# Last attention reordered: its closing between the softmax halves, named PSUM banks, and the output bias added by VectorE

## The edit

The stages of the attention get named banks in place of a ring given out by position, and the turned heads get the upper half of the output product's bank. TensorE makes the first half of the scores of pair p+1 at the end of stage p, and the second half after the heads of pair p-1. VectorE divides the heads and applies the closing's norm between the softmax halves, and adds the closing's stream and takes its statistics after the second half. The product with the row of ones is gone from the output product; VectorE adds that bias to the stream instead, before it takes the values. The first pair's queries, first scores and softmax are made inside the end of the ternary layer, with its keys spread by eight ScalarE instructions instead of two of GpSimd. `att3_probs_turned` is `probs_turned` with the new wait for a bank; GpSimd takes the roots one step earlier in its order.

```diff
+        if self.banks:
+            return self.banks[name]
...
+            same = [k for k, n in enumerate(self.names) if self.banks[n] == self.banks[name]]
+            at = same.index(j)
+            return self._emptied(p, same[at - 1], 0 if at else 1)
...
-        att3.pro = stage([("qk", "a")], 1)
-        att3.one = stage(scores4 + [("qk", "a"), ("p00", "a"), ("p01", "a"), ("v", "v"), ("p10", "a"), ("p11", "a")], 1)
-        att3.body = stage(scores4 + [("o", "v"), ("qk", "a"), ("p00", "a"), ("p01", "a"), ("oT", "a"), ("v", "v"),
-                                   ("p10", "a"), ("p11", "a")], PAIRS - 2)
-        att3.epi = stage(scores4 + [("o", "v"), ("p00", "a"), ("p01", "a"), ("oT", "a"), ("v", "v"), ("p10", "a"),
-                                    ("p11", "a"), ("o_last", "v"), ("oT_last", "a")], 1)
+        banks3 = {"s00": 2, "s01": 3, "s10": 0, "s11": 1, "o": 4, "qk": 5, "p00": 2, "p01": 3, "v": 4, "p10": 0,
+                  "p11": 1, "o_last": 4}
+        queries1, first2, second2 = [("qk", "a")], [("s00", "v"), ("s01", "v")], [("s10", "v"), ("s11", "v")]
+        turned3 = [("p00", "a"), ("p01", "a"), ("v", "v"), ("p10", "a"), ("p11", "a")]
+        att3.pro = stage(queries1 + first2, 1, banks=banks3)
+        att3.one = stage(second2 + queries1 + turned3 + first2, 1, banks=banks3)
+        att3.body = stage([("o", "v")] + second2 + queries1 + turned3 + first2, PAIRS - 2, banks=banks3)
+        att3.epi = stage([("o", "v")] + second2 + turned3 + [("o_last", "v")], 1, banks=banks3)
...
                 turn_normed(pe, outer_turn(p))
+            att3_queries(pe, att3.pro, 0, 0)
             turn_normed(pe, tern_turn(PAIRS - 3))
             ternary(PAIRS - 2)
             turn_normed(pe, outer_turn(PAIRS - 1))
+            att3_scores(pe, att3.pro, 0, 0, 0)
             turn_normed(pe, tern_turn(PAIRS - 2))
             ternary(PAIRS - 1)
...
+            att3_queries_taken(act, att3.pro, 0)
+            act.drain()
+            for k in range(8):
+                ins = act.activation(kx[:, :, k, :], k3.rearrange("p (c k) -> p c k", c=4), ACT.Copy,
+                                     scale=headmask8[:, k:k + 1])
+            ins.then_inc(h3["spread"].sem, 2)
             store_turned(act, tern_turn(PAIRS - 3), PAIRS - 3)
             store_rounded(PAIRS - 1)
+            act.preload_act_table(ACT.Exp)
             store_turned(act, tern_turn(PAIRS - 2), PAIRS - 2)
...
             last_norm(PAIRS - 2)
+            v.tensor_copy(vx[:, :, 16:18], parity[:, None, :].to_broadcast([P, 32, 2]))
             v.drain().then_inc(inputs_used, 2 * PAIRS)
             clipped(PAIRS - 1)
+            soft_in(v, att3.pro, 0, 0, 0, None, h3)
             ternary_added(PAIRS - 1)
+            soft_in(v, att3.one, 0, 0, 1, None, h3)
             last_norm(PAIRS - 1)
...
+        def att3_scores(pe, ring, i, p, u):
+            pe.wait_ge(*h3["spread"].at(p, u + 1))
+            for half in range(2):
+                settle(pe)
+                pe.wait_ge(*att3_free(ring, i, f"s{u}{half}"))
+            settle(pe)
+            for b in range(2):
+                c = 2 * u + b
+                for g in range(2):
+                    ins = pe.matmul(bank(ring.bank(f"s{u}{g}"))[b * S:(b + 1) * S, :],
+                                    q3[g * S:(g + 1) * S, c * S:(c + 1) * S],
+                                    kx[g * S:(g + 1) * S, c, :, :].rearrange("p h k -> p (h k)"),
+                                    start=True, stop=True)
+                    if b:
+                        ins.then_inc(banks_filled, 1)
...
-            def result(ring, i, name):
-                pe.wait_ge(*ring.emptied(i, name))
-                for u in range(2):
-                    pe.matmul(ybank[:, u, :], ones[:], rows[0:1, ROWS.index("l3_bo"), :], start=True, stop=False)
-                    ins = pe.matmul(ybank[:, u, :], o3T[:, u * P:(u + 1) * P], w("l3_wo"), start=False, stop=True)
+                    ins = pe.matmul(ybank[:, u, :], o3T[:, u * P:(u + 1) * P], w("l3_wo"), start=True, stop=True)
                 ins.then_inc(y_filled, 1)
...
+            def part(ring, i, p, turn):
+                if ring is s.body:
+                    pe.wait_ge(*ring.emptied_before(i, "p11"))
+                elif ring is s.epi:
+                    pe.wait_ge(*s.body.emptied(PAIRS - 3, "p11"))
                 if ring is not s.one:
-                    result(ring, i, "oT")
-                probs_turned(pe, ring, i, p, 1, h3["exp"])
-                if ring is s.epi:
+                    heads(ring, i, p - 1, "o")
+                att3_scores(pe, ring, i, p, 1)
+                if ring is not s.one:
+                    heads_turned(ring, i, "o")
+                if ring is not s.epi:
+                    settle(pe)
+                    att3_queries(pe, ring, i, p + 1)
+                settle(pe)
+                att3_probs_turned(pe, ring, i, p, 0)
+                if ring is not s.one:
+                    result(p - 1)
+                if turn:
+                    settle(pe)
+                    turn_normed(pe, g_of(s, p) - 1)
+                settle(pe)
+                values(ring, i, p)
+                if ring is s.one:
+                    turn_normed(pe, g_of(s, p))
+                settle(pe)
+                att3_probs_turned(pe, ring, i, p, 1, inputs_used)
+                if ring is not s.epi:
+                    settle(pe)
+                    att3_scores(pe, ring, i, p + 1, 0)
+                else:
                     turn_normed(pe, g_of(s, p))
                     pe.wait_ge(*ring.emptied(i, "p11"))
-                    settle(pe)
                     heads(ring, i, p, "o_last")
-                    heads_turned(ring, i, "oT_last", "o_last")
-                    result(ring, i, "oT_last")
-            steps3(pe, part)
+                    heads_turned(ring, i, "o_last")
+                    result(p)
+
+            part(s.one, 0, 0, False)
+            part(s.body, 0, 1, False)
+            with pe.Fori(2, PAIRS - 1) as p:
+                part(s.body, p - 1, p, True)
+            part(s.epi, 0, PAIRS - 1, True)
...
             def part(ring, i, p, turn):
-                if ring is s.pro:
-                    queries(ring, i)
-                    return
-                if turn == 1:
-                    store_turned(act, g_of(s, p), before(act, p))
                 soft_exp(act, p, 0, 8.0 ** -0.5, h3)
+                if ring is not s.one:
+                    heads_taken(p - 1)
                 if ring is not s.epi:
-                    queries(ring, i)
+                    att3_queries_taken(act, ring, i)
+                store_probs(act, ring, i, 0)
                 soft_exp(act, p, 1, 8.0 ** -0.5, h3)
-                for half in range(2):
-                    act.wait_ge(banks_filled, ring.filled(i, f"p0{half}"))
-                    act.activation(pT[:, 0, 4 * half:4 * half + 4, :].rearrange("p c t -> p (c t)"),
-                                   bank(ring.bank(f"p0{half}")), ACT.Copy).then_inc(act_emptied, 1)
-                if turn == 2:
+                if turn:
                     store_turned(act, g_of(s, p) - 1, p - 2)
-                if ring is not s.one:
-                    heads_turned(ring, i, "oT")
-                for half in range(2):
-                    act.wait_ge(banks_filled, ring.filled(i, f"p1{half}"))
-                    act.activation(pT[:, 1, 4 * half:4 * half + 4, :].rearrange("p c t -> p (c t)"),
-                                   bank(ring.bank(f"p1{half}")), ACT.Copy).then_inc(act_emptied, 1)
+                if ring is s.one:
+                    store_turned(act, g_of(s, p), PAIRS - 1)
+                store_probs(act, ring, i, 1)
                 if ring is s.epi:
                     store_turned(act, g_of(s, p), p - 1)
-                    heads_turned(ring, i, "oT_last")
-            act.preload_act_table(ACT.Exp)
-            steps3(act, part)
+                    heads_taken(p)
+
+            part(s.one, 0, 0, False)
+            part(s.body, 0, 1, False)
+            with act.Fori(2, PAIRS - 1) as p:
+                part(s.body, p - 1, p, True)
+            part(s.epi, 0, PAIRS - 1, True)
...
-            def part(ring, i, p, turn):
-                if ring is s.pro:
-                    v.tensor_copy(vx[:, :, 16:18], parity[:, None, :].to_broadcast([P, 32, 2]))
-                    return
-                v.drain()
-                soft_in(v, ring, i, p, 0, None, h3)
-                if turn == 2:
-                    end3[1](v, s, p - 2)
-                soft_in(v, ring, i, p, 1, None, h3)
-                if ring is not s.one:
-                    divided(ring, i, "o")
+            def values(ring, i, p):
+                v.tensor_tensor(pair(x_all, p), pair(x_all, p), row("l3_bo"), ALU.add)
                 v.wait_ge(banks_filled, ring.filled(i, "v"))
                 v.tensor_tensor(vx[:, :, 0:16].rearrange("p g (a e) -> p g a e", a=2),
```

(170 more changed lines are left out.)

14 lines of the change are left out of this document (7 added, 7 removed).

## The program it belongs to

```python
def _L3_xattn_ref(q, k, v, Wq, bq, Wk, bk, Wv, bv, Wo, bo):
    EMBED_DIM = 128
    NUM_HEADS = 16
    HEAD_DIM = EMBED_DIM // NUM_HEADS
    ...
    scores = jnp.einsum('bhqd,bhkd->bhqk', Q, K) / jnp.sqrt(jnp.float32(D))
    ...
    probs = jax.nn.softmax(scores, axis=-1)
    out = jnp.einsum('bhqk,bhkd->bhqd', probs, V)
    out = out.transpose(0, 2, 1, 3).reshape(B, S, E)
    return out @ Wo.T + bo
...
x = x + _L3_xattn_ref(_layernorm(x, axis=-1), ctx_1024, ctx_1024, L3_xattn_Wq, L3_xattn_bq, L3_xattn_Wk, L3_xattn_bk, L3_xattn_Wv, L3_xattn_bv, L3_xattn_Wo, L3_xattn_bo)
```

## The kernel as it stood

| what | value |
|---|---|
| time, median of 3 runs | 1184.57 us (1181.39 to 1186.33) |
| the profiled execution's own time | 1184.13 us |
| its span in the profile | 1182.4 us |
| mean granted clock of TensorE | 0.945 of full speed |
| TensorE matmuls busy | 1029.9 us (87%) |
| VectorE busy | 787.7 us (67%) |
| ScalarE busy | 545.1 us (46%) |
| GpSimd busy | 243.3 us (21%) |
| last attention, first query product to its last output product | 1000.6 to about 1129 us of the span |

### Profiler output for the unedited kernel

How to read it: one execution, slowest core, us unless ns; L and a number is a source line. 1 busy time by engine, 2 the same in 40 slices (tenths; PEclk the granted TensorE clock), 3 DMA queues, 4 the chain that set the end, 5 groups by cost and what they waited for, 6 DMA issues and landing times.

```text
span 1182.4 us, 33160 instructions
## 1 busy us (share of the span) xinstructions
PE 1029.9 (87%) x12406; PEld 831.0 (70%) x12406; DVE 787.7 (67%) x1885; ACT 545.1 (46%) x1043; POOL 243.3 (21%) x255
## 2 busy tenths in 40 slices
PE   5679999988999996999899999889998886889857
PEld 5458888866777775788678877667787764567625
DVE  6576677486777776555677577487767686566457
ACT  1224344645556554334465665456565532334233
POOL 4564222122222222321100000000000122333100
PEclk9978999999999998999999999999999997888769
DMA  9200000000000000000000000000000000000001
GB/s 362 121 2 1 0 0 0 1 2 2 1 0 0 0 1 1 2 0 2 1 2 0 0 0 2 2 2 0 0 0 1 1 1 1 1 0 0 1 0 36
DMA packets 5924, 16.20 MB, mean 14 GB/s; under 512 B 729, under 2 KB 4962, under 8 KB 5218
## 3 DMA queue, kind: packets, MB, share of 16 engines
q1 hardware_dynamic: 5858, 15.29, 3.3%
HBM read 14.24 MB, written 1.05 MB: 13 GB/s over the span
## 4 chain that ended last, share of the span: by engine, by line
PE 58%; DVE 14%; issue 14%; DVEq 8%; POOL 3%; ACT 3%; POOLq 1%; ACTq 0%
PE banks L1734 8%; PE banks L1807 5%; PE banks L1779 4%; PE banks L1441 4%; PE banks L909 3%; PE banks L1767 3%; PE banks L1136 3%; PE banks L1356 3%; PE banks L1795 2%; PE banks L1484 2%; PE banks L1558 2%; DVE xn L333 1%; PE banks L899 1%; PE banks L1471 1%; PE banks L2234 1%
## 5 line engine op out<-in xcount | busy, mean ns | idle before, releaser
L355 POOL TENSOR_TENSOR rstd<-var,nhalf 128x2 f32<-128x2 f32 x64 | 44.8, 700 | 329.4 <-DVE var L326 322.0
L1742 ACT ACTIVATE work<-banks 128x512 f32<-128x512 f32 x128 | 74.9, 600 | 70.6 <-PE banks L1734 70.6
L1337 ACT ACTIVATE work<-work 128x1024 f32<-128x1024 f32 x64 | 67.8, 1060 | 49.2 <-DVEq L1333 31.7
L1734 PE MATMUL banks<-xT_all,weights 128*128 (+1 forms) x384 | 86.2, 380 | 2.3 <-ACT work L1856 1.8
L1890 DVE TENSOR_TENSOR work<-banks,neg_mask 128x512 f32<-128x512 f32 x64 | 40.8, 686 | 63.2 <-PE banks L1767 61.5
L1734 PEld LDWEIGHTS banks<-xT_all,weights 128*128 128x128 f32 x384 | 71.5, 190 | 13.7 <-ACT work L1856 2.6
L947 ACT ACTIVATE work<-banks,weights 128x256 f32<-128x256 f32 x128 | 53.6, 472 | 56.8 <-PE banks L899 56.0
L1356 PE MATMUL banks<-ident,work 128*128 128x128 f32 x512 | 69.8, 290 | 10.8 <-DVE work L1347 8.1
L1356 PEld LDWEIGHTS banks<-ident,work 128*128 128x128 f32 x512 | 62.6, 150 | 18.6 <-DVE work L1347 9.2
L1807 PEld LDWEIGHTS banks<-weights,work 128*128 128x128 f32 x512 | 60.0, 196 | 14.8 <-ACT work L1856 14.8
L909 PE MATMUL banks<-weights,work 128*128 128x128 f32 x512 | 63.1, 276 | 4.9 <-DVE work L1027 4.5
(11 more groups left out here) (335 smaller groups left out, 2337.9 us busy)
## 6 DMA issues: line engine op xcount, KB each, us to landing
weights<-wpack SPq DMA_DIRECT2D x1, 5381.5 KB, 31.9
weights<-wpack SPq DMA_DIRECT2D x1, 2060.0 KB, 13.0
weights<-wpack SPq DMA_DIRECT2D x1, 2049.0 KB, 17.4
weights<-wpack SPq DMA_DIRECT2D x1, 1160.5 KB, 19.7
x_all<-x_in SPq DMA_DIRECT2D x2, 512.0 KB, 4.9
ctxT_all<-ctxT_in SPq DMA_DIRECT2D x1, 1024.0 KB, 6.1
out<-x_all SPq DMA_DIRECT2D x8, 128.0 KB, 1.8
rows<-rows_in SPq DMA_DIRECT2D x1, 832.0 KB
```

What stands on the lines that cost most here:

```text
L1337: act.activation(sm[:, u, :], sm[:, u, :], ACT.Exp, scale=scale).then_inc(h["exp"].sem, 1)
L1734: ins = pe.matmul(bank(ring.bank(f"qk{c}"))[:, j * PT:(j + 1) * PT], wt[:, 2 * (c % 4) + j, :], cols(src, p), start=True, stop=True)
L1742: act.activation(dst.rearrange("p c t -> p (c t)"), bank(ring.bank(f"qk{c}")), ACT.Copy) \
```

## Forecast, written ahead of the run

The prediction had TensorE and VectorE taking turns on the last attention's chain, 13.46 us a stage. Bias 6, scores' lead 5 and start 6 summed to 17 us saved, giving 1167 us, between 1156 and 1178.

## Measured

The edit saved 2.3% of the run time.

The changed kernel takes 1155.49 us (median; 1155.41 to 1156.04), beside 1182.98 us for the kernel before (1180.24 to 1186.33). The ratio is 0.9767 with a 95% interval of 0.9739 to 0.9796: faster by 27.5 us, some 10 us more than forecast and just under the range.

What follows compares the result with a forecast made beforehand.

Steps and rivals of the forecast that it cites:

- The heads: Last attention, TensorE: small head products stay at 28.8 us, 3.6 a pair, and run beside a softmax half.
- The bias: Output product: products with the row of ones leave TensorE, 9.5 us over eight pairs on the path; net 6 us.
- The give-back: VectorE pays one more 426 ns addition a pair, 3.4 us, most counted as lost because VectorE is nearly as busy.
- The lead of the scores: Attention loop: first softmax half runs under the heads, taking 5 us of VectorE's 10.4 us wait for scores.
- strongest way to the other side: Attention loop: closed ring waits every stage, giving back about 1.5 us a pair; time near 1191; chance of slower 0.06.
- The start: Ternary layer's end: making the first pair's queries, scores and softmax there saves perhaps 10 us, less about 4, 6 net.
- Give or take a little: End of the attention, where the bias rows run alone: only a little either way, outside the summed terms.

## Afterwards

### Why the direction was right and the size too small

**Main cause.** The new order and the alternating head products together make the gain, and neither does alone. (The order is meant here with its named banks, which were not tried apart, and with the first pair's head start.) The kernel with both, but the bias still a product with a row of ones on TensorE, takes 1157.8 us, 25 of the 27.5 us. With the order alone (heads and bias as before) it is 1174.8 us; with the alternating heads alone in the old kernel it is 1188.1 us, slower than the 1183.1 of that kernel. In the changed kernel the heads take 2.05 us in place of 3.29, so that VectorE, which divides them behind its first softmax half, no longer waits for them: with the old order of the head products put back it waits 0.5 to 1.5 us in every stage. The chain of waits then stays on VectorE through the loop, TensorE's granted clock there is 1.00 (0.83 to 0.97 before), and a stage is 11.85 us in place of 13.87.

**The heads: the step that failed.** The forecast took the head products as unchanged, 3.6 us of TensorE a pair, and so put their shortening at nothing. It passed over two exchanged loop lines, `for hp` ahead of `for b` in the heads, which belong to the change though the diff ahead of the forecast leaves them out. They make neighbouring products write to the two halves of the output rows, and TensorE runs them side by side: 64 take 2.05 us in place of 3.29, one every 32 ns in place of 51, each still 219 ns long. Putting the old order of the two lines back into the changed kernel cost 13 us (1168.5 against 1155.5), more than the 10.5 us by which the forecast fell short. The Trainium skill has this in "TensorE: Matmul & The Clock Gate", Part 3: products whose outputs start in different column groups run at once. The trace agrees, with a factor of 1.6 for two halves.

**The bias.** The forecast took 9.5 us off TensorE, gave 3.4 back for VectorE's addition "because VectorE is nearly as busy", and counted 6 net. In the old kernel the move alone saved 12.8 us (1169.1 against 1181.9). The give-back failed: a busy share was used where the wait ahead of that very place should have been read. VectorE sat idle 14.9 us over the eight pairs before it took the values; with the addition there 7.2 us are left. The saving was also larger than the rows of ones themselves: they and the products behind them went from 19.2 to 7.2 us of TensorE. In the changed kernel, where the other two parts have already taken TensorE off the chain, the same move is worth only 0.8 us a stage in the trace, and in time no more than the runs scatter (1157.8 with the row of ones back, 1155.5 without). The parts overlap and can't be added.

**The lead of the scores.** The forecast gave the order 5 us for running a softmax half under the heads. VectorE's wait for scores did fall in the changed kernel, from 10.4 to 3.7 us over the eight pairs, but with the order alone a stage is 14.38 us, no shorter than the 13.87 before. The forecast had named the reason as its strongest way to the other side: a closed ring, in which the heads on TensorE wait for VectorE's values, and those come last in the stage, behind the result on TensorE. With long heads and bias rows TensorE is on the chain nearly all the way round. That rival was real, and the change escaped it through the shorter heads: with them the stage is 12.63 us, the bias still on TensorE. The new order has a price of its own, too: it puts the closing's addition beside GpSimd's spreading, where with the order alone it took 1.37 us a pair in place of 0.43.

**The start.** Forecast 6 us, measured 6.7 in the trace up to the first division of the heads. Taking the first pair's head start back alone lost 4.1 us of it there and 5.1 us of time, so the head start was sized about right and somewhat too high; what gave the rest of this stretch was not tried.

**The end.** "Give or take a little" was wrong: from the seventh pair's division to the end the changed kernel saves 7.0 us. TensorE runs there mostly at the lower clock (granted 0.56 from 1105 to 1130 us before, 0.59 from 1090 to 1105 after). The last pair's heads before:

```profile
1117.94 5.82 PE L2234 MATMUL banks<-work 128*64 128x18 f32 x64
```

and after, with the output product behind them:

```profile
1093.95 3.61 PE L2293 MATMUL banks<-work 128*64 128x18 f32 x64
...
1099.77 1.22 PE L2309 MATMUL banks<-weights,work 128*128 128x128 f32 x4 [0.56 <-ACT work L2379]
```

The heads took 5.82 us and take 3.61, the output product with its bias took 3.0 and takes 1.2: 4 of the 7.0 us. These do not add up by parts either. With the old order of the heads put back alone the end is 1.7 us longer than in the changed kernel, and the last heads take 3.26 us, at a higher clock (0.77 from 1090 to 1105 us); with the bias put back alone it is 0.7 us shorter; with both back it is 5.1 us longer.

By stretches, the bias and the lead of the scores were forecast at 11 us and the loop gave 12.1, and the start was close, so the end is where most of the missing time lies. But that the 11 came near is luck: the heads were left out, the bias counted too low for the old order, and the order alone gave the loop nothing. A further 2.8 us of the difference between the two profiled executions lie ahead of the attention, where nothing was changed.

**Not settled.** How much of each difference is TensorE's clock and how much is waiting was not separated, and why the clock falls in just those stages in which it falls was not tried. Shown is the granted clock from 1025 to 1085 us: 0.91 before, 0.78 with the heads alone shortened, 0.86 with the order alone, 0.94 with the bias alone moved, and 1.00 in the changed kernel. Shorter heads and the bias on VectorE together in the old order were not run, so whether the order is needed once both are there is open; with the long heads and the bias on VectorE the old order took 1169.1 us and the new one 1168.5, so there the order gave nothing.

### What to carry to other kernels

Price an addition on another engine by the wait in front of the place where it will stand, not by that engine's busy share. Shortening work on an engine that then waits in the same ring can cost time, as it did here by 5 us; it paid once the order let the next piece start without that wait. So time an order and a shortening together as well as apart. Read every exchanged loop line of a diff: two head products that write to different halves of the output rows, one behind the other, took 64 ns here, where two that write to the same half took 103.

### What the runs showed of the hardware

**TensorE.** Shorter work made a slower kernel, 1188.1 us against 1183.1: in the old kernel with only the heads shortened, TensorE waited 2.06 us for VectorE and ran the next products at the lower clock, 1.98 us for sixteen value products in place of 1.09 (granted clock 1.00 from 1080 to 1085 us, 0.54 from 1088 to 1096). The Trainium skill, "TensorE: Matmul & The Clock Gate", Part 1, says that the engine runs at 1.2 GHz when it has been idle and at 2.4 GHz when busy. The trace agrees, with a ratio of 1.8 between the two times; that this wait was what lowered the clock is not shown. A product with a single row of ones took as long as one with 128 rows: 386 ns against 392 in the kernel before.

**VectorE beside GpSimd.** In the changed kernel some of VectorE's instructions lasted far longer while GpSimd spread the keys. Its timeline, a stage with the spreading and the last stage, which has none:

```profile
1077.58 3.94 POOL L2408 TENSOR_TENSOR work<-work,headmask 128x1024 f32<-128x1024 f32 x2 [6.80 <-ACT work L2370]
...
1078.74 1.02 DVE L1930 TENSOR_TENSOR x_all<-xr,rows 128x256 f32 x1
...
1080.56 0.99 DVE L334 TENSOR_SCALAR var<-mv 128x2 f32<-128x2 f32 x1
...
1090.15 0.42 DVE L1930 TENSOR_TENSOR x_all<-xr,rows 128x256 f32<-128x256 f32 x1
...
1091.37 0.17 DVE L334 TENSOR_SCALAR var<-mv 128x2 f32<-128x2 f32 x1
```

An addition of two operands from SBUF took 1.02 in place of 0.42 us, and a tiny instruction on two columns 0.99 in place of 0.17, ending as GpSimd's second instruction ended (1081.55 and 1081.52). The Trainium skill, "SBUF — State Buffer", Summary: rules for kernel authors, says that the one of the two engines that issues second is blocked until the first has finished, if VectorE reads two operands from SBUF while GpSimd reads there too, or uses both ports for one. The trace agrees for the addition; that the tiny instruction used both ports is not shown. Together it is 1.4 us of a stage of 12.0 that VectorE sets; a kernel without it was not tried.
